# A graph layer on one core: indices of the first edge step by DMA, and the threshold search in four groups

## Chip, cores, metric

The kernel runs on one core of a Trainium2 chip. The metric is the device time of one execution in microseconds, the median of several.

## What is computed

One message-passing layer with a residual and a layer norm, over N = 100000 nodes of 128 features and E = 50000 edges sorted by destination:

```python
msg_in = jnp.concatenate([h[src], h[dst], w[:, None]], axis=1)
msg = jax.nn.relu(msg_in @ W1 + b1) @ W2 + b2
agg = jax.ops.segment_max(msg, dst, num_segments=n)
agg = jnp.where((deg > 0)[:, None], agg, 0)
upd_in = jnp.concatenate([h, agg], axis=1)
out = jax.nn.relu(upd_in @ U1 + c1) @ U2 + c2
x = _layernorm(x + out)          # h is x
```

## The kernel before

The work is a software pipeline of 98 steps. Edge step k takes 512 edges: POOL gathers the source and destination rows of x (eight indirect DMAs of 128 rows, tiles xs and xd, four buffers R), PE transposes them (pXs, pXdH, L576), ScalarE copies them out (xdT, xsT, L690 and L691), PE forms the hidden message (w9 part L592, w1b L593, w1a L595) and the message (pM, L599), VectorE runs a segmented running maximum along the sorted edges (the scan, L933), ScalarE adds the bias (aggb), and PE multiplies the maxima by half of U1 (pAU, L608). ScalarE copies that to agu, and a DMA writes it to agu_d in DRAM, one row per edge.

Node step k takes 1024 nodes and runs four iterations (DELAY) behind edge step k. It loads eight windows of 128 rows of agu_d, one for each block of 128 nodes (window_loads, agw), matches their destinations against the nodes (match: near and lm), and picks the right rows by a matmul (pHn, L618) on top of x times the other half of U1 (L615). The second layer (pZn, L631), residual, bn_stats, root on ScalarE and normalise follow.

Where each window starts depends on the data. The threshold search finds, for each of 896 block boundaries (KN = 7 groups of 128), how many edges lie below. locate() on VectorE builds a comparison matrix where (four chunks c of 896 columns) from the sorted destinations, cuts() on PE multiplies it with the destinations du (28 products, 56 instructions, L568), positions() turns the counts into at_thr, SP writes them to pos_d in DRAM and reads them back as one row pos, and windows() clips that row to win_i, from which SP reads the addresses of the window loads. windows() also checks that no block has more than 128 rows (gap: subtract and reduce), for a slow path that this data does not take. locate, positions and windows are called in VectorE's iterations 0, 1 and 2, behind the scan; cuts in PE's iteration 1, ahead of the hidden message.

At the start SP loads the edge lists (ints, wrow), VectorE tests whether destinations are sorted and sends a flag that every engine reads. Indices are cast to floats (srcf, dstf), transposed by PE, and cast back as tables ends_t (tables 1 and 2), with a third table ld_t. ScalarE copies the indices of a step from ends_t to gi (gather_rows) and signals gi_ok, which POOL awaits before each step's gathers. Behind the first two tables VectorE splits row2 into three bf16 parts, then the weights (three_parts), which ScalarE and SP pass through DRAM as mask and weight loads (aux_load).

Every engine runs its own instruction list in order and meets the others at semaphores; iterations 0 to 7 are written out, then a loop of four steps runs to the tail.

Of the kernel before, what the change touches and what calls it, by code (L numbers as in the profile page):

```python
# [5 lines left out]
P = 128  # L6


def build(nc, x, src, dst, edge_weight, W1, b1, W2, b2, U1, c1, U2, c2, out):
# [33 lines left out]

    with ExitStack() as ctx:
# [39 lines left out]
        thr_i = sb("thr_i", [P, KQ, P], i32)  # L84
        thr = sb("thr", [P, KQ * P])
# [7 lines left out]
        bound_i, bound = sb("bound_i", [1, STEPS + 15, J], i32), sb("bound", [1, KN])  # L93
        pos = sb("pos", [1, KN])
        win = sb("win", [1, KN])
# [59 lines left out]

        padded = sem("padded")
# [23 lines left out]
        win_in = [[sem(f"win_in{k}_{h}") for h in range(2)] for k in range(R)]  # L180
        gi_ok = sem("gi_ok")
# [78 lines left out]
        def _(sp):  # L260
# [15 lines left out]

            sp.wait_ge(padded, 1)
# [12 lines left out]
            with sp.If(unsorted > 0):  # L290
                with sp.Fori(0, E // CW) as c:
                    sp.wait_ge(chunk_free, c + 1)
                    sp.dma_start(chunk[:, :], dst[ds(c * CW, CW)].rearrange("(a e) -> a e", a=1)
                                 .broadcast_to([P, CW])).then_inc(chunk_in, 16)
                sp.wait_ge(moved_out, 16 * 3 * CH * P)
                load_edges(*(t.rearrange("e a -> (e a)") for t in (src_d, dst_d, w_d)), sorted_in, sorted_in, sorted_in)
# [97 lines left out]
        def _(pool):  # L394
# [8 lines left out]
            pool.iota(thr_i[:, :, :], pattern=[[P, KQ], [P * KQ, P]], base=0, channel_multiplier=0)  # L403
            pool.iota(thrc_i[:, :], pattern=[[P, KQ]], base=0, channel_multiplier=P * KQ)
# [9 lines left out]
            with pool.If(unsorted > 0):  # L414
                for c in range(CH):
                    pool.iota(place_i[:, c * P:(c + 1) * P], pattern=[[1, P]], base=c * P * P,
                              channel_multiplier=P)
                pool.iota(chunk[:, :], pattern=[[1, CW]], base=0, channel_multiplier=0).then_inc(iota_ok, 1)
                pool.sem_inc(moved_free, 1)
                with pool.Fori(0, CH * P) as c:  # L420
                    pool.wait_ge(moved_ok, c + 1)
                    pool.nop(nofuse=True)
                    for k, t in ((1, src_d), (2, dst_d), (3, w_d)):
                        pool.indirect_dma_start(t[:, :], bass.IndirectOffsetOnAxis(ap=moved[:, 0:1], axis=0),
                                                moved[:, k:k + 1], None, bounds_check=E - 1, oob_is_err=False
                                                ).then_inc(moved_out, 16)
                    pool.wait_ge(moved_out, (c + 1) * 48)
                    pool.nop(nofuse=True)
                    pool.sem_inc(moved_free, 1)

            def gathers(i, u):
# [113 lines left out]
        def _(pe):  # L545
# [89 lines left out]
            def iteration(i, u):  # L635
                node, node_next = at(i, u, -DELAY), at(i, u, 1 - DELAY)
                edge_next, edge_past = at(i, u, 1), at(i, u, -1)
                if isinstance(i, int) and R * i + u == 1:
                    cuts()
# [9 lines left out]
                if real(*node):  # L649
                    node_updates(*node, 0)  # L650
# [7 lines left out]

            pe.wait_ge(tables_ok, 2)
# [8 lines left out]
        def _(act):  # L668
# [5 lines left out]

            act.wait_ge(consts_ok, 1)
# [92 lines left out]
        def _(dve):  # L768
# [45 lines left out]
            with dve.If(unsorted > 0):  # L814
# [41 lines left out]
                dve.wait_ge(sorted_in, 16 * 12)  # L856
# [9 lines left out]

            table(1, ends_t[:, 0, :], pXs)
# [5 lines left out]

            nc.vector.tensor_scalar(maskr[:, :, :].rearrange("r c l -> r (c l)"), lastf[:, :], NEG, None, ALU.mult)
            dve.wait_ge(edge_weight_in, 16 * 3)
            three_parts([wp[:, :, a, :] for a in range(3)], wrow[:, :, :])
            dve.nop(nofuse=True)
            dve.sem_inc(scratch_ok, 1)
# [6 lines left out]
            def locate():  # L885

                dve.wait_ge(iota_ok, 1)
                for t, t_i in ((thr[:, :], thr_i[:, :, :].rearrange("p q k -> p (q k)")), (thrc[:, :], thrc_i[:, :])):
                    link(nc.vector.tensor_scalar(t, t_i, float(SHIFTED * P), float(-SHIFT), ALU.is_ge, ALU.mult))
                    link(nc.vector.tensor_tensor(t, t, t_i, ALU.add))  # L890
# [11 lines left out]
                nc.vector.tensor_copy(bound[:, :], bound_i[:, :, :].rearrange("p t j -> p (t j)")[:, 0:KN])  # L902

            def positions():

                dve.wait_ge(cut_done, 1)
                for q in range(KQ):
                    bk, o = (pZn[0], pZn[1], pHn)[q // 3], (q % 3) * (P + 1)
                    link(nc.vector.tensor_scalar(below[:, :], bk[:, o:o + P], thrc[:, q:q + 1], None, ALU.is_lt,
                                                 ALU.add, accum_out=at_thr[:, q:q + 1]))  # L910
                    link(nc.vector.tensor_tensor(at_thr[:, q:q + 1], at_thr[:, q:q + 1], bk[:, o + P:o + P + 1],
                                                 ALU.add))
                nc.vector.tensor_scalar(at_thr[:, :], at_thr[:, :], float(-P), 0.0, ALU.add, ALU.max
                                        ).then_inc(pos_ok, 1)
# [64 lines left out]
            def iteration(i, u):  # L979
# [3 lines left out]
                if isinstance(i, int) and R * i + u < 3:  # L983
                    (locate, positions, windows)[u]()
# [11 lines left out]

            run(dve, iteration)
# [22 lines left out]
```

## Time and profile before

| | |
|---|---|
| median of 3 runs | 1179.8 us (1179.67 to 1181.22) |
| profiled execution | 1181.45 us, span 1179.6 us |
| PE busy | 1106.2 us, 94% of the span |
| VectorE busy | 944.7 us, 80% |
| POOL busy | 775.8 us, 66% |
| ScalarE busy | 585.8 us, 50% |

The span runs from the first to the last instruction of the profiled execution; its own time contains 1.85 us around that. POOL's time is nearly all spent on issuing gathers.

### The profile page before, as it was taken

What the parts mean: (1) busy time and instruction counts of PE and PEld (TensorE: products, weight loads), DVE (VectorE), ACT (ScalarE), POOL (GpSimd) and SP (SyncE); (2) the same over time, 40 slices, a digit from 0 to 9 for tenths busy, and PEclk for the clock granted to TensorE, in tenths of its full rate; (3) what the DMA queues carried; (4) which work ended last, traced back from release to release, by engine and by line L of the source; (5) the groups of instructions that cost most, each with busy time, mean ns of one, the idle gap of its engine ahead of it and who ended that gap; (6) DMA issues with size and microseconds to landing.
All of it is one profiled execution on the core that took longest, in us unless ns stands there. A gap on an engine that the chain in (4) does not pass through costs nothing.

```text
span 1179.6 us, 27771 instructions
## 1 busy us (share of the span) xinstructions
PE 1106.2 (94%) x6733; PEld 854.8 (72%) x6832; DVE 944.7 (80%) x3311; ACT 585.8 (50%) x1276; POOL 775.8 (66%) x799
## 2 busy tenths in 40 slices
PE   2579999999999999999999999999999999999972
PEld 1457777777777777777777777777777777777762
DVE  3468888888888888888888888888888888888884
ACT  1145555555555555555555555555555555555531
POOL 6777777777776676776777776766766767764000
PEclk9899999999999999999999999999999999999997
DMA  5158787878877877777878778778778787787551
GB/s 167 47 149 220 230 225 231 235 220 232 240 214 228 238 208 231 225 219 234 219 219 237 219 222 236 213 226 233 224 220 233 214 232 221 222 234 211 167 166 57
DMA packets 266765, 248.36 MB, mean 211 GB/s; under 512 B 37163, under 2 KB 204102, under 8 KB 266735
## 3 DMA queue, kind: packets, MB, share of 16 engines
q1 hardware_dynamic: 187789, 169.39, 49.7%
q0 software_dynamic: 25088, 51.43, 15.9%
q10 hardware_dynamic: 53858, 27.21, 8.0%
q8 instruction: 10, 0.16, 0.1%
q14 instruction: 20, 0.16, 0.0%
HBM read 169.50 MB, written 78.41 MB: 210 GB/s over the span
## 4 chain that ended last, share of the span: by engine, by line
PE 91%; DVE 3%; DMA 1%; issue 1%; ACT 1%; SPq 1%; POOL 0%; ACTq 0%; DVEq 0%
PE pZn L631 16%; PE pHn L618 14%; PE pHn L615 14%; PE pAU L608 7%; PE pM L599 7%; PE pXdH L593 7%; PE pXdH L595 7%; PE pXn L585 7%; PE pXs L576 4%; PE pXdH L576 4%; PE pXdH L592 2%; PE pZn L629 2%; PE pZn L568 1%; DMA agw<-agu_d 1%; DMA agu_d<-agu 0%
## 5 line engine op out<-in xcount | busy, mean ns | idle before, releaser
L438 POOL DMA_INDIRECT xs<-in_x_dram,gi x392 | 376.8, 961 | 182.5 <-issue 111.6
L438 POOL DMA_INDIRECT xd<-in_x_dram,gi x392 | 391.9, 1000 | 119.6 <-issue 118.0
L618 PEld LDWEIGHTS pHn<-lm,agw 128*128 128x128 f32 x1568 | 206.8, 192 | 94.1 <-issue 94.1
L975 DVE TENSOR_SCALAR on<-on,mv,rstd 128x128 f32<-128x128 f32 x784 | 226.7, 366 | 7.1
L719 ACT ACTIVATE hn<-pHn,c1c 128x512 f32<-128x512 f32 x196 | 134.7, 687 | 167.5 <-PE pHn L618 164.1
L631 PE MATMUL pZn<-u,hn 128*128 128x128 f32 x1568 | 206.6, 275 | 8.8 <-ACT hn L719 3.9
L631 PEld LDWEIGHTS pZn<-u,hn 128*128 128x128 f32 x1568 | 206.0, 192 | 7.2
L618 PE MATMUL pHn<-lm,agw 128*128 128x128 f32 x1568 | 207.5, 275 | 0.0
L615 PE MATMUL pHn<-xnT,u1a 128*128 128x512 f32 x392 | 201.3, 595 | 0.0
L956 DVE TENSOR_TENSOR on<-pZn,xn 128x512 f32<-128x512 f32 x196 | 134.8, 688 | 72.1 <-PE pZn L631 70.7
L933 DVE TENSOR_TENSOR_SCAN agg<-mk,agg,pM 128x512 f32<-128x512 bf16 x97 | 124.1, 1280 | 74.1 <-PE pM L599 74.1
L960 DVE BATCH_NORM_STATS2 stats<-on 128x6 f32<-128x128 f32 x784 | 171.0, 281 | 6.7
L695 ACT ACTIVATE h<-pXdH,b1c 128x512 f32<-128x512 f32 x98 | 67.3, 687 | 196.5 <-PE pXdH L595 194.7
L946 DVE TENSOR_TENSOR lm<-node_f,near 128x512 f32<-128x512 f32 x196 | 135.6, 692 | 6.7
L608 PEld LDWEIGHTS pAU<-u1b,aggb 128*128 128x128 f32 x784 | 102.9, 192 | 46.4 <-issue 46.4
L585 PEld LDWEIGHTS pXn<-ident,xn 128*128 128x128 f32 x784 | 95.2, 141 | 49.6 <-issue 49.6
L585 PE MATMUL pXn<-ident,xn 128*128 128x128 f32 x784 | 117.9, 273 | 0.0
L715 ACT COPY xnT<-pXn 128x512 f32<-128x512 f32 x196 | 115.2, 588 | 0.0
L701 ACT COPY agu<-pAU 128x512 f32<-128x512 f32 x98 | 57.3, 585 | 109.6 <-PE pAU L608 109.6
L599 PE MATMUL pM<-h,w 128*128 128x512 f32 x196 | 100.7, 596 | 3.1 <-ACT h L695 3.1
L608 PE MATMUL pAU<-u1b,aggb 128*128 128x128 f32 x784 | 103.3, 275 | 0.0
L593 PE MATMUL pXdH<-xdT,w1b 128*128 128x512 f32 x196 | 101.0, 597 | 1.5 <-ACT xdT L690 1.4
(102 smaller groups left out, 1085.3 us busy)
## 6 DMA issues: line engine op xcount, KB each, us to landing
agw<-agu_d SPq DMA_DIRECT2D x784, 64.5 KB
xn<-in_x_dram SPq DMA_DIRECT2D x98, 512.0 KB, 5.6
out_dram<-on SPq DMA_DIRECT2D x97, 512.0 KB
agu_d<-agu ACTq DMA_DIRECT2D x98, 258.0 KB
mk<-mask_d SPq DMA_DIRECT2D x98, 128.0 KB
xs<-in_x_dram,gi POOLq DMA_INDIRECT x392
xd<-in_x_dram,gi POOLq DMA_INDIRECT x392
w<-wpart_d SPq DMA_DIRECT2D x98, 9.0 KB
```

The costliest lines, as they stand in the source:

```text
L438: pool.indirect_dma_start(rows[:, u, j, :], None, x[:, :], bass.IndirectOffsetOnAxis(ap=gi[:, u, k, j:j + 1], axis=0)).then_inc(gathered[u ...
L585: last = nc.tensor.transpose(pXn[:, j * P:(j + 1) * P], xn[:, u, b * G + j, :], ident[:, :])
L593: nc.tensor.matmul(pXdH[:, :], w1b[:, :], xdT[:, :], start=False, stop=False)
L599: nc.tensor.matmul(pM[:, :], w2[:, :], h1[:, :], start=True, stop=True).then_inc(e_msg, 1)
L608: last = nc.tensor.matmul(pAU[:, j * P:(j + 1) * P], aggb[:, j * P:(j + 1) * P], u1b[:, :], start=True, stop=True)
L615: nc.tensor.matmul(pHn[:, :], u1a[:, :], xnT[:, b, :], start=True, stop=False)
L618: last = nc.tensor.matmul(pHn[:, :].rearrange("p (g j q) -> p j g q", j=G, q=P // G)[:, j], agw[:, u, b * G + j, 0:D], lm[:, b * G + j, :] ...
L631: last = nc.tensor.matmul(pZn[b][:, j * P:(j + 1) * P], hn[:, b, j * P:(j + 1) * P], u2[:, :], start=False, stop=(j == G - 1))
L946: nc.vector.tensor_tensor(lm[:, b * G:(b + 1) * G, :], node_f[:, b * G:(b + 1) * G, :], near[:, b, :].rearrange("p (g a) -> p g a", a=1).b ...
L956: nc.vector.tensor_tensor(z, pZn[b][:, :].rearrange("p (g d) -> p g d", g=G), xn[:, u, b * G:(b + 1) * G, :], ALU.add).then_inc(added, 1)
L960: last = nc.vector.bn_stats(stats[:, b, g, :], z[:, g, :])
L975: last = nc.vector.tensor_scalar(z[:, g, :], z[:, g, :], mv[:, b, g, 0:1], rstd[:, b, g:g + 1], ALU.subtract, ALU.mult)
```

## The change

Three things change.

1. The indices of edge step 0 no longer come from the tables. ScalarE issues two DMAs at the top of its list that load them from the inputs straight into gi; POOL waits for these (gi_in) in place of gi_ok for step 0, and gather_rows is left for steps 1 and up.
2. The threshold search is cut into four groups of two, two, two and one 128-column pieces (CUTS). locate() runs ahead of all iterations on VectorE and signals after each group. PE counts group 0 ahead of step 0's transposes, and groups 1 to 3 in iterations 0 to 2 behind the transposes of the next edge step. positions() of group g runs in iteration g, its trip through DRAM and its windows() in iteration g + 1. Counts use the banks of pZn alone.
3. Thresholds stay integers; only the last 128 columns need the shift. windows() is one operation on integers, and the gap check stays with the last group. On VectorE, mask and weight parts move ahead of the first two tables.

The branch for unsorted lists loads the first indices again; this data does not take it.

```diff
+    CUTS = ((0, 1), (2, 3), (4, 5), (6,))
...
             def iteration(i, u):
-                if isinstance(i, int) and R * i + u == 2:
-                    sp.wait_ge(pos_ok, 1)
-                    sp.dma_start(pos_d.rearrange("(p q) -> p q", q=KQ), at_thr[:, :]).then_inc(pos_out, 16)
-                    sp.wait_ge(pos_out, 16)
-                    sp.dma_start(pos[0:1, :], pos_d.rearrange("(a k) -> a k", a=1)).then_inc(pos_in, 16)
+                if isinstance(i, int) and 1 <= R * i + u <= len(CUTS):
+                    g = R * i + u - 1
+                    q0, q1 = CUTS[g][0], CUTS[g][-1] + 1
+                    sp.wait_ge(pos_ok, g + 1)
+                    sp.dma_start(pos_d[q0 * P:q1 * P].rearrange("(q p) -> p q", p=P), at_thr[:, q0:q1],
+                                 allow_slow_non_contiguous=True).then_inc(pos_out, 16)
+                    sp.wait_ge(pos_out, 16 * (g + 1))
+                    sp.dma_start(pos[0:1, q0 * P:q1 * P], pos_d[q0 * P:q1 * P].rearrange("(a k) -> a k", a=1)
+                                 ).then_inc(pos_in, 16)
...
+                    if isinstance(i, int) and R * i + u == HEAD * R - 1:
+                        sp.wait_ge(win_ok, len(CUTS))
                     window_loads(*nxt)
...
+            pool.wait_ge(gi_in, 32)
 
             def gathers(i, u):
-                pool.wait_ge(gi_ok, R * i + u + 1)
+                if reused(i) or u > 0:
+                    pool.wait_ge(gi_ok, R * i + u)
...
-            def cuts():
+            def cuts(g):
 
-                pe.wait_ge(where_ok, 1)
-                for q in range(KQ):
-                    bk = (pZn[0], pZn[1], pHn)[q // 3][:, (q % 3) * (P + 1):(q % 3 + 1) * (P + 1)]
+                pe.wait_ge(where_ok, g + 1)
+                if g > 1:
+                    pe.wait_ge(pos_ok, g - 1)
+                for q in CUTS[g]:
                     for c in range(CH):
-                        last = nc.tensor.matmul(bk, where[:, c, q * P:(q + 1) * P], du[:, c, :],
+                        last = nc.tensor.matmul(cut_columns(q), where[:, c, q * P:(q + 1) * P], du[:, c, :],
                                                 start=(c == 0), stop=(c == CH - 1))
...
-                if isinstance(i, int) and R * i + u == 1:
-                    cuts()
...
                 if real(*edge_next):
                     transpose_edges(*edge_next)
+                if isinstance(i, int) and R * i + u < len(CUTS) - 1:
+                    cuts(R * i + u + 1)
...
+            cuts(0)
             pe.wait_ge(tables_ok, 2)
             transpose_edges(0, 0)
...
+            for k, a in ((0, src), (1, dst)):
+                act.dma_start(gi[:, 0, k, :], a[0:EB].rearrange("(g p) -> p g", p=P),
+                              allow_slow_non_contiguous=True).then_inc(gi_in, 16)
             act.wait_ge(consts_ok, 1)
             nc.scalar.activation(eps2[:, :], eps[:, :], ACT.Sqrt)
             act.wait_ge(tables_ok, 2)
-            for u in range(R):
+            for u in range(1, R):
                 gather_rows(0, u)
...
-                for c in range(CH):
-                    link(nc.vector.tensor_scalar(where[:, c, :], thr[:, :], nextf[:, c:c + 1], None, ALU.is_le))
-                    last = nc.vector.scalar_tensor_tensor(out=where[:, c, :], in0=thr[:, :], scalar=du[:, c, 0:1],
-                                                          in1=where[:, c, :], op0=ALU.is_gt, op1=ALU.mult)
-                last.then_inc(where_ok, 1)
+                for g in CUTS:
+                    ks = slice(g[0] * P, (g[-1] + 1) * P)
+                    for c in range(CH):
+                        link(nc.vector.tensor_scalar(where[:, c, ks], thr_i[:, ks], nextf[:, c:c + 1], None, ALU.is_le))
+                        last = nc.vector.scalar_tensor_tensor(out=where[:, c, ks], in0=thr_i[:, ks],
+                                                              scalar=du[:, c, 0:1], in1=where[:, c, ks],
+                                                              op0=ALU.is_gt, op1=ALU.mult)
+                    last.then_inc(where_ok, 1)
...
-            def windows():
+            def windows(g):
 
-                dve.wait_ge(pos_in, 16)
-                link(nc.vector.tensor_scalar(bound[:, :], bound[:, :], float(ROWS - P), None, ALU.min))
-                link(nc.vector.tensor_tensor(win[:, :], pos[:, :], bound[:, :], ALU.min))
-                nc.vector.tensor_copy(win_i[:, :], win[:, :]).then_inc(win_ok, 1)
-                blocks = STEPS * J + 1
-                link(nc.vector.tensor_tensor(bound[:, 0:blocks], pos[:, 1:blocks + 1], win[:, 0:blocks], ALU.subtract))
-                link(nc.vector.tensor_reduce(worst[:, :], bound[:, 0:blocks], mybir.AxisListType.X, ALU.max))
-                nc.vector.tensor_scalar(flags[0:1, 1:2], worst[:, :], float(P), None, ALU.is_gt).then_inc(flag_ok, 1)
+                dve.wait_ge(pos_in, 16 * (g + 1))
+                ks = slice(CUTS[g][0] * P, (CUTS[g][-1] + 1) * P)
+                link(nc.vector.scalar_tensor_tensor(out=win_i[:, ks], in0=pos[:, ks], scalar=float(ROWS - P),
+                                                    in1=bound_i[:, :, :].rearrange("p t j -> p (t j)")[:, ks],
+                                                    op0=ALU.min, op1=ALU.min))
+                dve.nop(nofuse=True)
+                dve.sem_inc(win_ok, 1)
+                if g == len(CUTS) - 1:
+                    blocks = STEPS * J + 1
+                    link(nc.vector.tensor_tensor(gap[:, 0:blocks], pos[:, 1:blocks + 1], win_i[:, 0:blocks],
+                                                 ALU.subtract))
+                    link(nc.vector.tensor_reduce(worst[:, :], gap[:, 0:blocks], mybir.AxisListType.X, ALU.max))
+                    nc.vector.tensor_scalar(flags[0:1, 1:2], worst[:, :], float(P), None, ALU.is_gt
+                                            ).then_inc(flag_ok, 1)
...
-                if isinstance(i, int) and R * i + u < 3:
-                    (locate, positions, windows)[u]()
+                if isinstance(i, int) and 1 <= R * i + u <= len(CUTS):
+                    windows(R * i + u - 1)
+                if isinstance(i, int) and R * i + u < len(CUTS):
+                    positions(R * i + u)
...
+            locate()
             run(dve, iteration)
```

## Rows read from the trace of the kernel before

**Rows 1.** The page: busy time, share of the span and instructions of each engine.
```profile
PE 1106.2 (94%) x6733; PEld 854.8 (72%) x6832; DVE 944.7 (80%) x3311; ACT 585.8 (50%) x1276; POOL 775.8 (66%) x799
```

**Rows 2.** Table of stretches: length, busy of each engine, PE clock, DMA share, GB/s.
```profile
400.00:1000.00 600.00, 597.17 (x3664) 462.71 (x3717) 504.64 (x1777) 321.05 (x700) 421.93 (x432) 1.00 0.79 225
```

**Rows 3.** The chain that ended last, in order: start us, us, what.
```profile
3.77 1.64 DMA ints<-in_dst_dram
...
11.83 0.50 ACT gi L673 x4
12.33 0.63 issue
...
21.99 2.83 DMA xd<-in_x_dram,gi
...
34.82 0.53 DVE thr L889
...
44.98 7.51 PE pZn L568 x48
52.49 0.89 PE pHn L568 x8
...
75.72 1.02 PE pXdH L593 x2
...
84.39 0.44 PE pXs L576 x4
...
87.03 0.86 PE pXdH L593 x2
...
98.17 0.86 PE pXdH L593 x2
```

**Rows 4.** Timeline of POOL's gathers: start us, us, instruction, idle before.
```profile
14.50 0.94 POOL L438 DMA_INDIRECT xs<-in_x_dram,gi  x1 [0.30 <-issue]
15.75 0.94 POOL L438 DMA_INDIRECT xs<-in_x_dram,gi  x1 [0.30 <-issue]
...
38.84 1.56 POOL L438 DMA_INDIRECT xd<-in_x_dram,gi  x1 [0.31 <-issue]
...
65.14 0.94 POOL L438 DMA_INDIRECT xd<-in_x_dram,gi  x1 [0.30 <-issue]
...
75.87 1.46 POOL L438 DMA_INDIRECT xd<-in_x_dram,gi  x1 [0.30 <-issue]
```

**Rows 5.** POOL's reading of the flag: ns min/median/max, first and last start us.
```profile
L413 POOLq TENSOR_LOAD <-flags x1: 499/499/499, 7.4 to 7.4; - x1
```

**Rows 6.** DMA: queue q1 from 10.9 to 12 us, and b1c's load.
```profile
q1 hardware_dynamic: 346, 0.00, 14.8%
...
b1c<-in_L_gnn_b_dram SPq DMA_DIRECT2D x1, 0.5 KB, 2.0
```

**Rows 7.** Timeline of VectorE: casts, the search, the gap check, residual.
```profile
12.47 0.28 DVE L797 CAST part<-row 1x256 bf16<-1x256 f32 x1
...
19.46 0.69 DVE L865 COPY ld_t<-pM 128x512 f32<-128x512 f32 x1 [1.21 <-PE pM L551]
...
38.43 1.15 DVE L896 SCALAR_TENSOR_TENSOR where<-thr,du,where 128x896 f32<-128x896 f32 x1
...
39.50 0.68 DVE L895 TENSOR_SCALAR where<-thr,nextf 128x896 f32<-128x896 f32 x1
...
45.94 0.62 DVE L902 CAST bound<-bound_i 1x896 f32<-1x896 int32 x1
...
69.79 0.96 DVE L924 TENSOR_REDUCE worst<-bound 1x1 f32<-1x785 f32 x1
...
82.68 0.69 DVE L956 TENSOR_TENSOR on<-pZn,xn 128x512 f32<-128x512 f32 x1 [0.72 <-issue]
```

**Rows 8.** Timeline of ScalarE: xdT of step 5.
```profile
85.30 0.58 ACT L690 COPY xdT<-pXdH 128x512 f32<-128x512 f32 x1
```

**Rows 9.** Waits of SP's queue, 20 to 130 us: total us, times, longest.
```profile
SPq L370 <- DMA pos_d<-at_thr: 2.0, 1, 2.0
```

More of the change, by code:

```diff
@@ L80, in build @@
         ld_t = sb("ld_t", [P, CH * P])
-        thr_i = sb("thr_i", [P, KQ, P], i32)
-        thr = sb("thr", [P, KQ * P])
+        thr_i = sb("thr_i", [P, KN], i32)
+        shift = sb("shift", [P, KN - (KQ - 1) * P])
         thrc_i, thrc, at_thr = sb("thrc_i", [P, KQ], i32), sb("thrc", [P, KQ]), sb("at_thr", [P, KQ])
@@ L92, in build @@
         below = sb("below", [P, P])
-        bound_i, bound = sb("bound_i", [1, STEPS + 15, J], i32), sb("bound", [1, KN])
+        bound_i = sb("bound_i", [1, STEPS + 15, J], i32)
         pos = sb("pos", [1, KN])
-        win = sb("win", [1, KN])
+        gap = sb("gap", [1, KN])
         win_i = sb("win_i", [1, KN], i32)
@@ L154, in build, with cut_columns @@
         pZn = [bank("pZn0"), bank("pZn1")]
+        def cut_columns(q):
+            bk, n = pZn[q // 2 % 2], q % 2
+            return bk[:, n * (P + 1):(n + 1) * (P + 1)]
         padded = sem("padded")
@@ L180, in build @@
         win_in = [[sem(f"win_in{k}_{h}") for h in range(2)] for k in range(R)]
+        gi_in = sem("gi_in")
         gi_ok = sem("gi_ok")
@@ L275, in load_edges, with first_indices @@
                 load_list(wrow[:, :, :].bitcast(i32), weight, E, weight_done)
+            def first_indices(src, dst, done):
+                for k, a in ((0, src), (1, dst)):
+                    sp.dma_start(gi[:, 0, k, :], a[0:EB].rearrange("(g p) -> p g", p=P),
+                                 allow_slow_non_contiguous=True).then_inc(done, 16)
             sp.wait_ge(padded, 1)
@@ L295, in _ @@
                 sp.wait_ge(moved_out, 16 * 3 * CH * P)
-                load_edges(*(t.rearrange("e a -> (e a)") for t in (src_d, dst_d, w_d)), sorted_in, sorted_in, sorted_in)
+                moved_lists = [t.rearrange("e a -> (e a)") for t in (src_d, dst_d, w_d)]
+                load_edges(*moved_lists, sorted_in, sorted_in, sorted_in)
+                sp.wait_ge(gi_in, 32)
+                first_indices(moved_lists[0], moved_lists[1], sorted_in)
             def node_load(i, u):
@@ L429, in _ @@
                     pool.sem_inc(moved_free, 1)
+                pool.wait_ge(sorted_in, 16 * 14)
+                pool.nop(nofuse=True)
+            pool.wait_ge(gi_in, 32)
             def gathers(i, u):
-                pool.wait_ge(gi_ok, R * i + u + 1)
+                if reused(i) or u > 0:
+                    pool.wait_ge(gi_ok, R * i + u)
                 if reused(i):
@@ L649, in iteration @@
                 if real(*node):
+                    if isinstance(i, int) and R * i + u == DELAY:
+                        pe.wait_ge(pos_ok, len(CUTS))
                     node_updates(*node, 0)
@@ L673, in gather_rows @@
                 nc.scalar.copy(gi[:, u, :, :], ends_t[:, :, ds((R * i + u) * G, G)]).then_inc(gi_ok, 1)
+            for k, a in ((0, src), (1, dst)):
+                act.dma_start(gi[:, 0, k, :], a[0:EB].rearrange("(g p) -> p g", p=P),
+                              allow_slow_non_contiguous=True).then_inc(gi_in, 16)
             act.wait_ge(consts_ok, 1)
@@ L865, in table @@
                 nc.vector.tensor_copy(t, bk[:, 0:CH * P]).then_inc(tables_ok, 1)
+            nc.vector.tensor_scalar(maskr[:, :, :].rearrange("r c l -> r (c l)"), lastf[:, :], NEG, None, ALU.mult)
+            dve.wait_ge(edge_weight_in, 16 * 3)
+            three_parts([wp[:, :, a, :] for a in range(3)], wrow[:, :, :])
+            dve.nop(nofuse=True)
+            dve.sem_inc(scratch_ok, 1)
             table(1, ends_t[:, 0, :], pXs)
@@ L872, in _ @@
             dve.sem_inc(parts_ok, 1)
[L874 to L878, printed above, removed]
             link(nc.vector.scalar_tensor_tensor(out=ldf[:, :], in0=flat[1], scalar=float(-SKIP), in1=lastf[:, :],
@@ L887, in locate @@
                 dve.wait_ge(iota_ok, 1)
-                for t, t_i in ((thr[:, :], thr_i[:, :, :].rearrange("p q k -> p (q k)")), (thrc[:, :], thrc_i[:, :])):
-                    link(nc.vector.tensor_scalar(t, t_i, float(SHIFTED * P), float(-SHIFT), ALU.is_ge, ALU.mult))
-                    link(nc.vector.tensor_tensor(t, t, t_i, ALU.add))
+                high = thr_i[:, (KQ - 1) * P:KN]
+                link(nc.vector.tensor_scalar(shift[:, :], high, float(SHIFTED * P), float(-SHIFT), ALU.is_ge, ALU.mult))
+                link(nc.vector.tensor_tensor(high, high, shift[:, :], ALU.add))
+                link(nc.vector.tensor_scalar(thrc[:, :], thrc_i[:, :], float(SHIFTED * P), float(-SHIFT), ALU.is_ge,
+                                             ALU.mult))
+                nc.vector.tensor_tensor(thrc[:, :], thrc[:, :], thrc_i[:, :], ALU.add)
                 nc.vector.tensor_copy(du[:, :, 0:P], ints[:, 1, :, :])
@@ L901, in locate, with positions @@
                 link(nc.vector.memset(base_f[:, STEPS - 1:STEPS], float(N - NB)))
[L902 to L909, printed above, removed]
+            def positions(g):
+                dve.wait_ge(cut_done, g + 1)
+                for q in CUTS[g]:
+                    bk = cut_columns(q)
+                    link(nc.vector.tensor_scalar(below[:, :], bk[:, 0:P], thrc[:, q:q + 1], None, ALU.is_lt,
@@ L910, in positions @@
                                                  ALU.add, accum_out=at_thr[:, q:q + 1]))
-                    link(nc.vector.tensor_tensor(at_thr[:, q:q + 1], at_thr[:, q:q + 1], bk[:, o + P:o + P + 1],
-                                                 ALU.add))
-                nc.vector.tensor_scalar(at_thr[:, :], at_thr[:, :], float(-P), 0.0, ALU.add, ALU.max
+                    link(nc.vector.tensor_tensor(at_thr[:, q:q + 1], at_thr[:, q:q + 1], bk[:, P:P + 1], ALU.add))
+                q0, q1 = CUTS[g][0], CUTS[g][-1] + 1
@@ L914, in positions @@
+                nc.vector.tensor_scalar(at_thr[:, q0:q1], at_thr[:, q0:q1], float(-P), 0.0, ALU.add, ALU.max
                                         ).then_inc(pos_ok, 1)
-            def windows():
-                dve.wait_ge(pos_in, 16)
-                link(nc.vector.tensor_scalar(bound[:, :], bound[:, :], float(ROWS - P), None, ALU.min))
-                link(nc.vector.tensor_tensor(win[:, :], pos[:, :], bound[:, :], ALU.min))
-                nc.vector.tensor_copy(win_i[:, :], win[:, :]).then_inc(win_ok, 1)
-                blocks = STEPS * J + 1
-                link(nc.vector.tensor_tensor(bound[:, 0:blocks], pos[:, 1:blocks + 1], win[:, 0:blocks], ALU.subtract))
-                link(nc.vector.tensor_reduce(worst[:, :], bound[:, 0:blocks], mybir.AxisListType.X, ALU.max))
-                nc.vector.tensor_scalar(flags[0:1, 1:2], worst[:, :], float(P), None, ALU.is_gt).then_inc(flag_ok, 1)
+            def windows(g):
[4 more added lines that the diff above has]
+                                                    op0=ALU.min, op1=ALU.min))
+                dve.nop(nofuse=True)
+                dve.sem_inc(win_ok, 1)
[6 more added lines that the diff above has]
+                                            ).then_inc(flag_ok, 1)
```

6 lines of the change are left out of this document (3 added, 3 removed).

## The prediction

> **What bounds the kernel now.** I read the page first. PE is busy for 94% of the span [rows 1], and the table of stretches says where: from 400 to 1000 us PE works 597 of 600 us at the full granted clock [rows 2]. Nothing can be won there by another engine, so a gain must come from the two ends. The chain of work that ended last, read from time 0, shows the start. I call T_k the start of edge step k's w1b matmul (L593): T_4 is 75.72, T_5 87.03, T_6 98.17 [rows 3]. From T_5 on a step takes 11.14 us and the chain is PE alone, so whatever moves T_5 moves the end by as much.
>
> Ahead of T_4 the chain goes through other engines [rows 3]. The destination list lands at 5.41; the indices reach gi at 11.83; after 0.63 of issue POOL's first gather starts at 12.96, and step 0's rows have landed at 24.82. At 34.82 VectorE begins the search for block thresholds (thr and where), which holds the chain to 44.98; then PE counts for 8.4 us (7.51 and 0.89, in 56 instructions), and only at 53.4 does step 1 begin. A third stream runs beside this: POOL issues eight gathers a step, 1.25 us apart when clean, so 10.0 us a step. Step 4's last one ends at 66.08 and step 5's last at 77.33 [rows 4]. That is the stream to watch, for it is hardly faster than PE.
>
> **The change, part by part.**
>
> *Gathers start from indices loaded by DMA.* POOL needs the flag of the sort and the two lists. It reads the flag at 7.4 in 0.5 us [rows 5]; some 0.2 more goes to the branch (my estimate), and the 0.63 of the first issue [rows 3] puts the gather at 8.7. The lists are two DMAs of 512 elements of 4 bytes, issued by ScalarE ahead of its first activation, by my estimate at 1 to 2.3 us. The nearest rows are the 4-byte biases [rows 6]: b1c's 128 elements land 2.0 us after issue, and 346 such packets pass in 1.1 us. At that flow 1024 packets take 3.3 us, so the lists are in by 6.5 to 7.8, ahead of POOL. They share the DMA engines with the destination list. The 346 packets cost 14.8% of 16 engines for 1.1 us, 0.0075 us each, so 1024 cost each engine 0.5 us; I put all of it on the destination list and on all behind it. First gather at 9.2, 3.8 earlier. Bounds: 8.1 (no delay and no 0.63), and 12.0 if the whole 3.3 us falls on the destination list.
>
> The Trainium skill, "DMA: Bandwidth & Descriptors", Rules for kernel authors, speaks against such a load: a strided last dim becomes one descriptor per element. The packets of the biases, one per element, agree. Its section Queues, rings and completion order adds that an engine takes its queue rows in turn, which describes the 12.0 better than my 9.2 and is a rival below.
>
> *Search ahead of step 0, cut in four.* The conversion of thresholds falls from 896 to 128 columns. Of the comparison, an 896-column tensor_scalar takes 0.68 and its partner 1.15 [rows 7]. A 256-column cast took 0.28, and by columns the partner takes about 0.37. One piece is thus 0.65, four make 2.6 a group, the half-sized group 1.6: 9.4 in all against 7.3 now, which bounds it from below. It starts behind the third table, ld_t, done at 20.15 now [rows 7]; three_parts of the weights and of row2 only swap places. With the 0.5 of delay and the short conversions the first group is ready near 24, the last near 31, and the run of steps begins near 32.
>
> *Counting spread.* A group costs PE 16 instructions, the last 8: at 0.11 each (the 0.89 for 8) 1.8, up to twice that while the clock is at its lower level (estimate). Group 0 waits in front of step 0's transposes: 24 to 27.5, T_0 about 29.5, 1 later than now. Groups 1 to 3 stand behind the transposes of the next step, beside ScalarE's work for it; without search and gathers PE and ScalarE would give steps of about 7.4 us (53.4 to 75.72 is three of them now), T_4 near 59. That is well ahead of the next limit.
>
> *POOL is then the bound.* Gathers that coincide with VectorE run long: the one at 38.84 took 1.56, 0.62 over. The 48 gathers of six steps took 64.4 us, from 12.96 to 77.33, where clean ones take 59.7: 4.7 lost. The operations nearest in time are one-input ones on VectorE: where's tensor_scalars, 2.7 us now and 4.0 in sixteen pieces; four of 896 columns at 0.62 (thr, bound twice, win_i) that vanish, 2.5 us [rows 7]; and some 1.6 that stay (du, node_f, base_f, by columns). 6.8 us become 5.6; by proportion 4.0 are lost, 0.7 less, 0.2 of it by step 4. Bounds 2.4 and 6.
>
> The Trainium skill, "SBUF — State Buffer", Who interferes with whom, says that such an operation holds the ports VectorE shares with GpSimd, and that the other waits to its end. The gather at 38.84 agrees: it ends 0.2 after the tensor_scalar of 39.50. By that rule a piece of 0.27 holds up a gather by no more than 0.27, 2.2 us over the search, and the end would come 1.1 sooner.
>
> Landing takes 1.9 after the last gather's end (24.82 against 22.9 [rows 3]). Step 4 lands at 66.08-3.8-0.2+1.9 = 64.0; two transposes (0.44 each), xdT 0.58 [rows 8] and 0.4 of issue and w9 matmul (estimate) give T_4 = 65.9. Step 5 lands at 77.33-3.8-0.7+1.9 = 74.7; from its transposes to T_5 is 2.64 now (84.39 to 87.03), so T_5 cannot be under 77.4.
>
> *windows of the last group.* It now sits in iteration 4, with the check of gaps: 0.2 (128 columns, estimate), two of 0.96 (the reduce at 69.79 and its like), 0.14 (estimate), 2.3 us ahead of residual, which today starts at 82.68 after 0.72 idle [rows 7]. Residual is 1.6 late. Behind it stand the match of step 1, which has 3 us to spare, and by var_ok ScalarE's root, behind which xdT of step 5 is queued. xdT starts at 85.30 now, T_4 + 9.58 [rows 8]; 1.6 later, with its 0.58 and the 0.4, T_5 = T_4 + 12.1 = 78.0 (11.3 now), 0.6 above the gather limit.
>
> *SP's queue.* Each group is written out and read back; the write's wait is 2.0 us [rows 9]. SP waits for at_thr with mask, window and node loads queued behind it. A group's at_thr follows the scan of its step, and the window loads of that iteration wait for agu_d, written later; the masks are loaded two steps ahead. Cost nothing; without that cover 2.0 us an iteration, four times.
>
> **Sum.** T_5 goes from 87.03 to 78.0, -9.0; I take back 0.3 for iteration 5, while VectorE catches up (estimate). Gain 8.7 us. The profiled execution took 1181.45 (span 1179.6), the median is 1179.8; the sum is a difference and I take it from the median: **1171.1 us**.
>
> **Rivals.**
>
> *The lists crowd the destination list.* Everything at the start is 3.3 later than without; first gather at 12.0. Step 5 lands at 77.33-0.96-0.7+1.9 = 77.6, T_5 80.2, gain 6.5 with the same 0.3: 1173.3. For it: the destination list is in flight just then; against: the biases' packets kept the engines 14.8% busy. If the gathers gain nothing, 1174. The Trainium skill's rule on turns, named above, would make it so.
>
> *POOL loses little and windows hide.* First gather at 8.1, 2.4 lost: step 4 lands at 61.7, T_4 63.6, T_5 75 to 75.8: gain 11 to 12, 1168 to 1168.6. For it: the clean gathers at 14.50 and 15.75, with VectorE at work; against: 9.4 us of search in POOL's first two steps.
>
> *Slower.* One mechanism: the 4-byte packets go one after another on each engine. b1c's 2.0 us are 8 packets an engine if spread over 16, at most 0.25 each; 64 would take 16 us, gi would be in at 17 to 18.3. T_5 stays at 87 when the first gather starts at 18.8 (77.33+5.86-0.7+1.9+2.64); from there gain turns to loss, over 0.2% from 21.2. On 8 engines instead of 16 it would start near 34: 1195. Against it: 346 packets in 1.1 us.
>
> *No change.* The same mechanism with a start at 16.4 to 21.2, or a new wait in iterations 5 to 8 (win_ok of four, at SP) that eats 7 us: 1177.5 to 1182.
>
> **Chances.** Forecast (1169 to 1173) 0.62; crowded lists (1173 to 1177.4) 0.18; larger gain (under 1169) 0.09; no change 0.05; slower 0.06. A measurement of this kernel can tell 0.2%, 2.4 us, from no change: faster 0.89, same 0.05, slower 0.06. The range takes the forecast, nearly all of the second case and the near part of the third: 1168 to 1176.5.
>
> **What would show it.** Right: first gather near 9; T_0 29 to 30; PE's waits ahead of the transposes of steps 2 to 4 end with a gather landing; T_4 near 66, T_5 near 78, 11.14 a step from there. Wrong: gi landing after 10; lastf starting after 6.5; T_4 set by cut_done or where; SP holding window loads in iterations 3 to 7; a pace other than 11.14.

## The result, and the profile after

The changed kernel takes 1197.62 us (median of 4 runs, 1195.84 to 1198.64), the kernel before 1180.51 us (4 runs, 1179.67 to 1181.71): a ratio of 1.0143, interval 1.0125 to 1.016. It is 17.1 us slower where 8.7 us of gain were forecast. The profiled execution took 1195.84 us, with a span of 1193.8 us.

The page first: busy time and share of each engine.

```profile
PE 1108.0 (93%) x6733; PEld 856.7 (72%) x6832; DVE 949.0 (79%) x3338; ACT 586.3 (49%) x1275; POOL 773.8 (65%) x799
```

No engine has much more to do than in [rows 1]; VectorE, with 4.3 us, has the most added. The table of stretches (length, busy of each engine, PE clock, DMA share, GB/s) says where the time went:

```profile
75.00:100.00 25.00, 10.10 (x57) 8.38 (x58) 8.97 (x25) 3.35 (x7) 18.89 (x21) 0.73 0.57 110
400.00:1000.00 600.00, 597.16 (x3663) 462.67 (x3716) 503.96 (x1781) 321.06 (x700) 420.97 (x432) 1.00 0.79 225
```

The middle is that of [rows 2]. The loss is at the start: from 75 to 100 us PE works 10.10 us of 25. The starts of w1b (T_k, L593 before, L620 after) place it:

| T_k, us | T_0 | T_1 | T_2 | T_3 | T_4 | T_5 | T_6 |
|---|---|---|---|---|---|---|---|
| before | 28.04 | 53.44 | 60.91 | 68.32 | 75.72 | 86.86 | 98.01 |
| after | 30.43 | 37.45 | 53.16 | 60.56 | 70.61 | 100.72 | 113.36 |
| after, less before | +2.4 | -16.0 | -7.8 | -7.8 | -5.1 | +13.9 | +15.3 |

(The prediction's T_5 of 87.03 and T_6 of 98.17 are pieces of the chain, which begin some 0.17 us behind the matmul's own start.) Up to T_1 the change wins 16 us. Half of that goes between T_1 and T_2, and 19 us more between T_4 and T_5. From T_6 on a step takes 11.15 us again; the 15.3 us of T_6 lie between the 17.1 of the medians and the 14.2 of the two profiled spans. The chain of work that ended last (start us, us, what) names the spender:

```profile
3.78 1.93 DMA ints<-in_dst_dram
...
37.12 9.16 DMA pos_d<-at_thr
46.30 4.38 DMA pos<-pos_d
50.70 0.42 DVE win_i L958
...
52.65 8.90 DMA pos_d<-at_thr
61.57 4.32 DMA pos<-pos_d
65.92 0.42 DVE win_i L958
...
67.86 7.43 DMA pos_d<-at_thr
...
84.20 8.01 DMA pos_d<-at_thr
92.23 2.60 DMA pos<-pos_d
...
100.93 1.71 PE pXdH L620 x2
```

All four trips of at_thr through DRAM stand on the path; the writes and reads of these rows add up to 44.8 us between 37 and 95. SP's waits from 20 to 130 us (total us, times, longest) say the same:

```profile
SPq L389 <- DMA pos_d<-at_thr: 32.0, 4, 8.8
```

Before it was one wait of 2.0 [rows 9]. The same write takes about four times as long, for 1 KB at most. Why the path takes each trip in full is seen in VectorE's timeline (start us, us, instruction, idle before; its first two rows belong to the search):

```profile
21.13 0.35 DVE L933 TENSOR_SCALAR where<-thr_i,nextf 128x256 f32<-128x256 int32 x1
21.52 0.48 DVE L934 SCALAR_TENSOR_TENSOR where<-thr_i,du,where 128x256 f32<-128x256 int32 x1
...
36.92 0.17 DVE L951 TENSOR_SCALAR at_thr<-at_thr 128x2 f32<-128x2 f32 x1
...
50.70 0.41 DVE L958 SCALAR_TENSOR_TENSOR win_i<-pos,bound_i 1x256 int32<-1x256 f32 x1 [8.15 <-DMA pos<-pos_d]
...
52.46 0.17 DVE L951 TENSOR_SCALAR at_thr<-at_thr 128x2 f32<-128x2 f32 x1
...
65.92 0.41 DVE L958 SCALAR_TENSOR_TENSOR win_i<-pos,bound_i 1x256 int32<-1x256 f32 x1 [7.65 <-DMA pos<-pos_d]
...
78.17 0.41 DVE L958 SCALAR_TENSOR_TENSOR win_i<-pos,bound_i 1x256 int32<-1x256 f32 x1 [9.15 <-DMA pos<-pos_d]
...
94.85 0.28 DVE L958 SCALAR_TENSOR_TENSOR win_i<-pos,bound_i 1x128 int32<-1x128 f32 x1 [7.18 <-DMA pos<-pos_d]
```

windows of group g stands ahead of positions of group g+1 in VectorE's list, so a trip starts only when the one before has ended: win_i at 50.70, 65.92, 78.17, 94.85, 12 to 17 us apart where a step before took 7 to 11. And something else is late, in PE's timeline:

```profile
48.12 1.11 PE L603 MATMUL pXs<-ident,xs 128*128 128x128 f32 x4 [6.00 <-DMA xd<-in_x_dram,gi]
```

PE waits 6 us for step 2's gathered rows, though POOL works on time. The first gather of its timeline, and the last of step 2:

```profile
9.31 1.55 POOL L464 DMA_INDIRECT xs<-in_x_dram,gi  x1 [1.44 <-issue]
...
39.75 0.94 POOL L464 DMA_INDIRECT xd<-in_x_dram,gi  x1 [0.30 <-issue]
```

That gather ended at 40.69 and its rows came 7.4 us later, 1.8 after the write of pos_d had landed (37.12 + 9.16 = 46.28). The clean landing of [rows 3] takes 1.9. The DMA queues from 39 to 46 us (packets, MB, share of 16 engines) of this kernel:

```profile
q0 software_dynamic: 85, 0.18, 78.4%
```

POOL's queue q0 began 85 packets in 7 us, and they occupied the engines for 78% of that time; what is usual is shown with the experiment on pieces 64 bytes apart. The write's own packets are another matter. From 38 to 39 us the view of the queues has

```profile
q1 hardware_dynamic: 272, 0.00, 14.5%
```

which is 256 pieces and 16 packets more, and from 39 to 46 us it has no row of q1. By these records the pieces have gone through the DMA engines within 2 us of their issue; the 7 us up to the landing at 46.28 come behind that.

### The profile page after: what moved, and what is told of

Read it like the earlier page. It is cut to its first block, busy times and chain, and to the rows that moved or that the text cites. A ratio compares the mean times of both kernels' runs of the same rounds, so it can differ in the third digit from the quotient of the medians.

```text
span 1193.8 us, 27812 instructions
## 1 busy us (share of the span) xinstructions
PE 1108.0 (93%) x6733; PEld 856.7 (72%) x6832; DVE 949.0 (79%) x3338; ACT 586.3 (49%) x1275; POOL 773.8 (65%) x799
## 4 chain that ended last, share of the span: by engine, by line
PE 87%; DVE 5%; DMA 4%; issue 1%; SPq 1%; ACT 1%; DVEq 0%
PE pZn L658 15%; PE pHn L645 14%; PE pHn L642 14%; PE pAU L635 7%; PE pXn L612 7%; PE pXdH L620 7%; PE pXdH L622 7%; PE pM L626 7%; PE pXs L603 3%; PE pXdH L603 3%; DMA pos_d<-at_thr 3%; PE pXdH L619 2%; PE pZn L656 2%; DMA pos<-pos_d 1%; DVE where L934 1%
## 5 line engine op out<-in xcount | busy, mean ns | idle before, releaser
L620 PE MATMUL pXdH<-xdT,w1b 128*128 128x512 f32 x196 | 101.0, 597 | 1.5 <-ACT xdT L723 1.5
```

Source lines behind the costliest of these rows:

```text
L620: nc.tensor.matmul(pXdH[:, :], w1b[:, :], xdT[:, :], start=False, stop=False)
```

## Experiments

**The theory** after this reading: the pattern of the write is the cost. Before, each of 128 partitions writes seven neighbouring values, 28 bytes, "(p q) -> p q". After, each value is a piece of 4 bytes, and neighbours in DRAM come from different partitions, "(q p) -> p q". **Rivals:** the trip costs by its number (four for one), or the waits in VectorE's list cost whatever the write takes, or the first indices' load disturbs the start.

### The write in 8-byte pieces

```diff
-                    sp.dma_start(pos_d[q0 * P:q1 * P].rearrange("(q p) -> p q", p=P), at_thr[:, q0:q1],
+                    sp.dma_start(pos_d[q0 * P:q1 * P].rearrange("(p q) -> p q", p=P), at_thr[:, q0:q1],
...
-            pool.iota(thr_i[:, :], pattern=[[P, KN]], base=0, channel_multiplier=0)
+            for q0, n in ((0, 2), (2, 2), (4, 2), (6, 1)):
+                pool.iota(thr_i[:, q0 * P:(q0 + n) * P].rearrange("p (q k) -> p q k", q=n),
+                          pattern=[[P, n], [n * P, P]], base=q0 * P * P, channel_multiplier=0)
...
```

> Changed kernel, but the two thresholds of a partition are neighbours, so groups 0 to 2 write 128 pieces of 8 bytes to pos_d instead of 256 of 4; group 3 still writes 128 pieces of 4. Neighbours theory (the write is slow because many short pieces fall into the same short stretch of memory and wait for each other, about 0.5 us each with 16 in a row): writes of groups 0 to 2 fall from 9 to 4 or 5 us, that of group 3 stays at 8, time about 1183 to 1187. Pieces theory (each piece 33 ns, one after another): the same 4 or 5 us for groups 0 to 2, and 4 for group 3. Trips theory (the four trips meet the gathers' traffic, their layout does not matter): writes stay at 8 to 9 us, 1196.

Measured: 1179.18 us (10 runs) against 1180.82, ratio 0.9989 (0.9979 to 1.0), faster than I expected. The chain of waits of this kernel:

```profile
37.46 3.86 DMA pos_d<-at_thr
...
45.69 4.33 DMA pos_d<-at_thr
...
54.44 3.96 DMA pos_d<-at_thr
...
67.31 8.04 DMA pos_d<-at_thr
75.37 2.16 DMA pos<-pos_d
```

The groups of two pieces take about 4 us, half of what they took. The last group has one value a partition, so it is still 128 neighbouring pieces of 4 bytes: 8.04, as in the changed kernel. Its trip stands ahead of residual in VectorE's iteration 4, and T_5 is 83.46. 18.4 us come from the pattern of three writes.

### No trip through DRAM

PE turns the column into a row by a product with the identity, VectorE copies it out, and windows follows in the same iteration.

```diff
+            def rows(g):
+                pe.wait_ge(pos_ok, g + 1)
...
+                for j, q in enumerate(CUTS[g]):
+                    last = nc.tensor.matmul(pHn[0:1, j * P:(j + 1) * P], at_thr[:, q:q + 1], ident[:, :],
+                                            start=True, stop=True)
+                last.then_inc(pos_in, 1)
...
-                    sp.dma_start(pos_d[q0 * P:q1 * P].rearrange("(q p) -> p q", p=P), at_thr[:, q0:q1],
...
+                link(nc.vector.tensor_copy(pos[:, ks], pHn[0:1, 0:len(CUTS[g]) * P]))
...
```

> Changed kernel without the trip through DRAM: PE turns each column of at_thr into a row with a matmul by the identity, VectorE copies it to pos and clips it in the same iteration. If the trip is the whole loss, the rest of the prediction holds: first gather at 9.3, gathers set the pace to step 5, T_5 at 75 to 78, 1168 to 1172 us. If the search ahead of step 0 or POOL's bound costs by itself, T_5 is later than 80 and the time 1174 or more.

Measured: 1170.85 us (4 runs, 1170.23 to 1171.43) against 1180.82, ratio 0.991 (0.9894 to 0.9927). Everything the change was to bring is there once the trip is gone: T_4 65.03, T_5 77.40. It has the lowest median of this study and beats both kernels; the kernel with pieces 64 bytes apart, below, comes within 0.7 us of it, and their runs overlap.

### The kernel before, with 4-byte pieces

```diff
-                    sp.dma_start(pos_d.rearrange("(p q) -> p q", q=KQ), at_thr[:, :]).then_inc(pos_out, 16)
+                    sp.dma_start(pos_d.rearrange("(q p) -> p q", p=P), at_thr[:, :],
+                                 allow_slow_non_contiguous=True).then_inc(pos_out, 16)
...
-            pool.iota(thr_i[:, :, :], pattern=[[P, KQ], [P * KQ, P]], base=0, channel_multiplier=0)
+            pool.iota(thr_i[:, :, :], pattern=[[P * P, KQ], [P, P]], base=0, channel_multiplier=0)
...
```

> Kernel before with the changed kernel's layout of thresholds: its single write goes out as 896 pieces of 4 bytes, neighbours in memory from different partitions, instead of 128 pieces of 28 bytes. Neighbours theory: the write takes 8 to 9 us as in the changed kernel, since a stretch still takes 16 pieces; about 6 us later for the windows, 1184 to 1187. Pieces theory: 896 times 33 ns, 30 us, 1205 or more. Trips theory: 2 to 3 us, 1180.

Measured: 1191.15 us (4 runs) against 1180.82, ratio 1.0082 (1.0065 to 1.0099): 10.3 us lost by the pattern alone, in one trip and with nothing else of the change; I had expected 4 to 7. Its chain:

```profile
62.46 9.90 DMA pos_d<-at_thr
72.39 4.92 DMA pos<-pos_d
```

896 pieces take 9.90 us, 256 pieces 7.4 to 9.2, 128 pieces 8.0. So it isn't the number of pieces that sets the time, and the pattern costs without four trips, too.

### 4-byte pieces, 64 bytes apart

The number and size of the pieces, their partitions and the queue are those of the change; only their places in DRAM are spread.

```diff
...
+                    wide_d = pos_d[q0 * P * 16:q1 * P * 16]
-                    sp.dma_start(pos_d[q0 * P:q1 * P].rearrange("(q p) -> p q", p=P), at_thr[:, q0:q1],
+                    sp.dma_start(wide_d.rearrange("(q p s) -> p q s", p=P, s=16)[:, :, 0], at_thr[:, q0:q1],
...
-                    sp.dma_start(pos[0:1, q0 * P:q1 * P], pos_d[q0 * P:q1 * P].rearrange("(a k) -> a k", a=1)
+                    sp.dma_start(pos[0:1, q0 * P:q1 * P], wide_d.rearrange("(a k s) -> a k s", a=1, s=16)[:, :, 0],
...
```

> Changed kernel with each 4-byte element of pos_d 64 bytes from the next, so that no two pieces are neighbours; the read back gathers 256 pieces of 4 bytes. Neighbours theory: the write falls from 9 to 2 or 3 us; the read may be longer than 4.4 by its pieces; 1172 to 1180. Pieces theory and trips theory: the write stays at 8 to 9 us, 1196 or more.

Measured: 1171.57 us (4 runs, 1170.71 to 1176.22) against 1180.82, ratio 0.9931 (0.9908 to 0.9954). The tile pos_d of this kernel:

```profile
DMA to landing us min/median/max: 1.6/2.3/2.6
```

and the same row of the changed kernel:

```profile
DMA to landing us min/median/max: 7.4/8.5/9.2
```

Where the pieces lie in DRAM is the whole price, 6 us a write and 26 us of the kernel. The four trips and the load of the first indices are still there, so those two rivals fall. The queue q0 of this kernel in the same 39 to 46 us:

```profile
q0 software_dynamic: 182, 0.39, 23.9%
```

Twice the packets of the changed kernel in a third of the engines' time.

### 4-byte pieces, 8 bytes apart

```diff
...
+                    wide_d = pos_d[q0 * P * 2:q1 * P * 2]
+                    sp.dma_start(wide_d.rearrange("(q p s) -> p q s", p=P, s=2)[:, :, 0], at_thr[:, q0:q1],
...
```

> The spread version with 8 bytes from element to element instead of 64, so half as many pieces share a stretch as in the changed kernel, each still 4 bytes. Neighbours theory: all four writes take about 4 us, like the pieces of 8 bytes did; 1174 to 1178. If the length of a piece counts and not its neighbours: 8 to 9 us and 1194 or more. If any gap between pieces is enough: 2 to 3 us, 1172.

Measured: 1178.44 us (10 runs) against 1180.34, ratio 0.9982 (0.9972 to 0.9992). Its chain:

```profile
37.48 4.40 DMA pos_d<-at_thr
...
46.48 3.27 DMA pos_d<-at_thr
...
55.76 4.38 DMA pos_d<-at_thr
...
69.56 4.58 DMA pos_d<-at_thr
```

3.3 to 4.6 us with 4-byte pieces every 8 bytes, 3.9 to 4.3 with 8-byte pieces without gaps. Both put eight pieces into 64 bytes. So it is pieces per stretch, not bytes per piece, that counts: sixteen 7.4 to 9.9, eight 3.3 to 4.6, one 1.6 to 2.6, and the 28-byte pieces of before, a little over two, 2.3. T_5 is 83.45, as with the 8-byte pieces, though the last write is shorter than the 8.04 there: it is issued 2.3 us later, and the read behind it takes 3.40 in place of 2.16.

### The waits in VectorE's list taken out of line

The clips of groups 0 to 2 go to iteration 3, behind its positions; the slow writes stay.

```diff
-                dve.wait_ge(pos_in, 16 * (g + 1))
+                if g in (0, len(CUTS) - 1):
+                    dve.wait_ge(pos_in, 16 * (len(CUTS) - 1 if g == 0 else len(CUTS)))
...
-                if isinstance(i, int) and 1 <= R * i + u <= len(CUTS):
-                    windows(R * i + u - 1)
+                if isinstance(i, int) and R * i + u == len(CUTS):
+                    windows(len(CUTS) - 1)
...
+                if isinstance(i, int) and R * i + u == len(CUTS) - 1:
+                    for g in range(len(CUTS) - 1):
+                        windows(g)
```

> Changed kernel with its slow writes, but VectorE clips the first three groups together in iteration 3 instead of waiting for each trip at the head of iterations 1 to 3; the wait of group 3 in iteration 4 stays. If VectorE's waits in line are what the slow trips cost, T_3 falls to 56 or less and the time to 1183 to 1188, with the last trip and the window loads queued behind the trips at SP still to pay. If the late landing of gathers beside the writes, or SP's queue alone, is the cost, T_3 stays near 60 and the time at 1193 or more.

Measured: 1192.07 us (4 runs) against 1180.34, ratio 1.0112 (1.0094 to 1.0129). T_2 is 52.94 and T_3 60.34, as in the changed kernel (53.16, 60.56), though VectorE waits for no trip ahead of iteration 3. In its place the chain has the gathers:

```profile
39.88 7.62 DMA xd<-in_x_dram,gi
```

A gather issued at 39.88 lands at 47.50; the clean ones of [rows 3] needed 2.83. Moving VectorE's waits for groups 0 to 2 wins 5.5 us; 20.5 more separate this kernel from the one with pieces 64 bytes apart. VectorE still waits twice, for the three clips together and for the last group, 12.4 us in all, so what all its waits cost is not shown.

### A crowded write that nobody waits for

To the kernel with pieces 64 bytes apart, behind each trip, a second write of the same values into neighbouring addresses of another tensor. Only the end of the program waits for it.

```diff
+        idle_d = nc.dram_tensor("idle_d", (KN,), f32).ap()
...
+                    sp.dma_start(idle_d[q0 * P:q1 * P].rearrange("(q p) -> p q", p=P), at_thr[:, q0:q1],
+                                 allow_slow_non_contiguous=True).then_inc(idle_out[g], 16)
...
```

> The spread version plus, behind each trip, a second write of the same numbers in the changed kernel's dense layout to a place that nobody reads, with no wait until the end of the program. If a dense write of 4-byte pieces also holds up the DMA traffic beside it, the gathers of step 2 land near 47 although nobody waits for the write, T_2 goes from 46 to 51 or more, and the time to 1175 to 1182. If only those who wait for the write pay, T_5 stays at 77.5 and the time at 1171 to 1172.

Measured: 1188.63 us (4 runs) against 1179.88, ratio 1.0067 (1.005 to 1.0084): some 17 us over the kernel that it is added to, by 3.5 KB that nobody reads. That is more than I expected of it. The tile idle_d of this kernel:

```profile
DMA to landing us min/median/max: 8.5/8.7/9.2
```

PE's timeline, step 2:

```profile
48.35 1.12 PE L610 MATMUL pXs<-ident,xs 128*128 128x128 f32 x4 [6.19 <-DMA xd<-in_x_dram,gi]
```

The tile agw from 60 to 100 us (us and times that its reader sat idle for it):

```profile
DMA agw<-agu_d: 17.0, 3
```

and the chain:

```profile
60.77 5.30 DMA pos_d<-at_thr
...
76.23 5.86 DMA pos_d<-at_thr
```

The first idle write is issued at 39.4 and lands about 48. Step 2's gathers, in POOL's queue, land with it. The window loads cost 17.0 us of waits where the kernel without this write has 2.9. Two writes of pos_d, at most 2.6 there, take 5.30 and 5.86, and a third 7.7. One window load took SP 3.55 us to issue, where 0.33 is usual. A crowded write thus holds up gathers of another queue while it lasts, and the loads and writes behind it. These last are issued by SP like the idle write itself, so for them it is not shown whether another queue would have spared them. T_5 is 91.02 (77.52 without), T_6 107.58 (88.67).

### The first indices from the tables, in the new order

The kernel with pieces 64 bytes apart, its step-0 indices again by gather_rows.

```diff
...
-            for k, a in ((0, src), (1, dst)):
-                act.dma_start(gi[:, 0, k, :], a[0:EB].rearrange("(g p) -> p g", p=P),
-                              allow_slow_non_contiguous=True).then_inc(gi_in, 16)
...
-            for u in range(1, R):
+            for u in range(R):
                 gather_rows(0, u)
...
```

> The spread version (each element of pos_d 64 bytes apart) with the first indices taken from the tables again, which in this order of VectorE's work are ready at 14.5. If POOL's gathers set the pace from step 0 to step 5, the first gather moves from 9.5 to about 15.3, T_5 from 77.5 to about 83, and the time to 1176 to 1178. If something else sets it, 1172.

Measured: 1175.91 us (6 runs) against 1180.34, ratio 0.9965 (0.9952 to 0.9979). The first gather starts at 15.54 in place of 9.47, and the load by DMA is worth 4.3 us here. The last write of pos_d takes 3.8 us in this kernel, the longest with 64 bytes from piece to piece and no crowded write beside it.

### The first indices by DMA, in the kernel before

```diff
...
+            for k, a in ((0, src), (1, dst)):
+                act.dma_start(gi[:, 0, k, :], a[0:EB].rearrange("(g p) -> p g", p=P),
+                              allow_slow_non_contiguous=True).then_inc(gi_in, 16)
...
+            pool.wait_ge(gi_in, 32)
...
```

> Kernel before with the indices of step 0 loaded by DMA and nothing else of the change. Gathers start at 9.3 instead of 13, step 0's message and so the search come 3.5 earlier, and step 1 with them: T_5 about 83.5, 1176 to 1178. If the loads crowd the destination list (the rival of the prediction), the flag is 3 us later and the gain 0 to 1.

Measured: 1179.68 us (10 runs) against 1180.34, ratio 0.9996 (0.9987 to 1.0006): nothing, which I had not expected. The first gather starts at 9.44, 3.5 earlier, but T_0 is 28.40. The chain:

```profile
20.30 4.30 DMA mask_d<-mask
...
24.62 0.37 SPq L322
...
25.03 2.74 DMA w<-wpart_d
...
28.02 0.59 PE pXdH L606
```

Step 0's hidden message waits for the weights' row, which SP loads only when ScalarE's mask write has landed. Then T_1 stands behind the search, as before. So the load pays with the rest of the change and not alone.

## Why the prediction was wrong

**The step that failed** is "SP's queue": "the write's wait is 2.0 us [rows 9] ... Cost nothing; without that cover 2.0 us an iteration, four times". I took the duration from a row with another pattern: 28-byte pieces, one a partition. The change's pattern stood in the diff, 4 bytes each, and neighbours from different partitions. Each write took 7.4 to 9.2 us and its read 2.6 to 4.4. The order of VectorE's list then put the trips end to end, and the writes held the gathers and window loads up. So a step that was put at nothing, and at 2.0 us an iteration without its cover, cost 26 us: that is what the kernel gains when nothing but the places of the pieces changes. With the pieces 64 bytes apart VectorE waits for no trip and the kernel takes 1171.57 us. That this is so near the forecast 1171.1 is partly luck, as terms below cancel.

**The rivals.** "Slower" suspected 4-byte packets, but at the index loads, where the price is not, and as packets going one after another on each engine; the 272 packets of the write pass within one microsecond and the wait comes behind them. The new wait at SP under "no change" was another one, win_ok of four. Of the signs of error that I listed, one came: SP holding window loads in iterations 3 to 7.

**What came out**, in the changed kernel unless said:

- First gather at 9.31, forecast 9.2. The destination list landed at 5.71 rather than 5.41 [rows 3], so 1024 index elements delayed it by some 0.3 where 0.5 was allowed and 3.3 was the rival "the lists crowd the destination list". VectorE's first operation on it starts at 5.44 to 5.63 in the three kernels without that load and at 5.73 to 5.89 in the eight with it. That rival falls.

- The search was under-priced. A pair of operations on 256 columns takes 0.35 and 0.48, about 0.8 by the starts, forecast 0.65. The search lasts from 21.13 to 33.6, 12.5 us for 9.4, and the iterations begin at 34.6, forecast near 32; T_0 is 30.43 (29.5). It costs nothing, since the gathers bind behind it: with the pieces apart PE waits for them ahead of steps 2, 3 and 4.
- T_4 and T_5 of the kernel with pieces apart are 65.53 and 77.52, forecast 65.9 and 78.0, but by terms that cancel. Rows of its chain:

```profile
59.89 2.48 DMA xd<-in_x_dram,gi
...
70.17 4.62 DMA xd<-in_x_dram,gi
```

  The 48 gathers run from 9.47 to 71.11, 61.6 us; 59.7 would be clean. So 1.9 are lost, not the 4.0 of the forecast and less than its bound of 2.4. Step 4's rows land at 62.37, forecast 64.0. The gain is given back in two places. PE, having waited 2.49 us for those rows, is granted 1.2 GHz for much of the next 4 us (0.57 in its table of stretches):

```profile
62.00:66.00 4.00, 3.58 (x14) 3.05 (x15) 1.02 (x3) 1.58 (x4) 2.91 (x4) 0.57 0.80 201
```

  so that landing to T_4 takes 3.2 us, forecast 1.9. And step 5's rows land 3.7 us after the last gather's end, not 1.9, at 74.79 (forecast 74.7).
- By the rule of the Trainium skill, "SBUF — State Buffer", Who interferes with whom, that a VectorE operation which holds the shared ports blocks GpSimd to its end, a gather beside the search loses no more than one short operation. The trace agrees: five of the ten gathers between 21 and 34 us are lengthened, by 0.1 to 0.2 each and 0.9 in all, within the 2.2 that the prediction drew from that rule for the search. Two of them in POOL's timeline:

```profile
25.49 1.06 POOL L465 DMA_INDIRECT xd<-in_x_dram,gi  x1 [0.30 <-issue]
26.86 1.16 POOL L465 DMA_INDIRECT xd<-in_x_dram,gi  x1 [0.30 <-issue]
```

- windows of the last group delays the root as said: ScalarE's timeline of the same kernel has

```profile
76.38 0.30 ACT L757 ACTIVATE std<-mv,eps 128x4 f32<-128x4 f32 x1 [1.32 <-DVE mv L1010]
```

  But it is not worth the 0.6 that I gave it: without the trip, with windows an iteration earlier and no such wait, T_5 is 77.40.
- The pace behind T_6 is 11.15 us, forecast 11.14.

The Trainium skill, "DMA: Bandwidth & Descriptors", Specifications, says that below 512 bytes a DMA engine reads, changes and writes back. All pieces here are far below that, and they cost 1.6 to 9.9 us a write; the measurement shows that the size alone doesn't set the price. That neighbours in one stretch wait for each other's turn would fit the numbers; no run shows it.

**What stays open:** whether the stretch that counts is 64 bytes or another length (only pitches of 4, 8 and 64 were tried), what a crowded write still waits for once its packets have gone through, and whether the traffic of other queues stands in the DMA engines or at the DRAM. Of the 26 us between the changed kernel and the one with pieces apart, the clips out of line won 5.5, and the write that nobody waits for, by itself, cost 17; how the two overlap is not told apart.

## What to carry to other kernels

Take a DMA's duration from a row with the same pattern on both sides, not from the same line under another: when a rearrange changes, its row is void. For small values scattered from partitions into DRAM, look at how many pieces fall next to each other: keep a partition's values together, spread the pieces, or turn the column into a row on PE. A price "hidden by other work" also wants its bound: ask what stands behind the waiting instruction when the price is four times the row.

## What the runs showed of the hardware

- A write of 4-byte pieces from different partitions to neighbouring addresses takes 7.4 to 9.9 us, for 128, 256 or 896 pieces alike; at every 8 bytes 3.3 to 4.6, at every 64 bytes 1.6 to 2.6, and once 3.8.
- The 256 pieces of the changed kernel's first such write are gone from the queue's records within 2 us of the issue, and it lands 9.16 us after the issue.
- While such a write lasts, gathers of another queue hardly finish: those that otherwise land 1.5 to 3.7 us after their end took 6.7 to 7.6, and 3.5 KB of such writes cost a kernel 17 us without anybody waiting for them.
- Reading cost less here: 1024 elements of 4 bytes from DRAM, spread over partitions, delayed a neighbouring load by some 0.3 us.
